# A graph-attention layer: every second tile of x is turned by a transposing DMA instead of by TensorE

## The chip, the cores and the metric

The kernel runs on one core of a Trainium2 chip. The metric is the device time of one execution in microseconds (us). Three runs of the kernel before gave 837.35, 839.0 and 839.17 us, median 839.0. One more execution was profiled; it took 838.9 us, of which the span from the first to the last instruction is 837.1.

## The reference

Eight graphs (B = 8) of N = 2048 nodes with D = 256 features go through one attention layer, a residual and a layer norm:

```
Wh = x @ W                                   # (8, 2048, 256)
s1, s2 = Wh @ a[:256], Wh @ a[256:]
e = leaky_relu(s1[:, :, None] + s2[:, None, :], 0.2)
e = where(adj > 0, e, -9e15)                 # adj: (8, 2048, 2048) int32
h = softmax(e, axis=-1) @ Wh
out = layernorm(x + h)                       # over the features, eps 1e-5
```

## The kernel before

x is cut into 128 tiles of 128 nodes (`STEPS`), 16 to a graph; four tiles are a group, and there are 32 groups. The main loop has one step for each tile s of output rows: TensorE multiplies the weights of 128 destination rows with the values of all 16 source tiles of the graph (`aggregate`, L478 and L479, fp16 matmuls of 512 and 256 columns), and the other engines finish the row before and prepare later ones. A step is named by its group G and its place c (0 to 3) in it, s = 4G + c. "Even" and "odd" are meant of s or of a tile's number n.

The projection of x runs sixteen tiles ahead of the aggregation. In step s, tile n = s + 16 is projected, and tile n + 1 is turned so that its features lie on the partitions:

- TensorE's `x_tile` (L463) turns the tile, two 128x128 fp32 transposes into a bank of `ps_x`;
- ScalarE's `x_high` (L593) copies the bank, scaled, into the upper fp16 half of `xT`;
- VectorE's `x_low` (L745) subtracts, and writes the lower fp16 half;
- one step later TensorE's `project` (L470) multiplies both halves with the fp16 halves of W, six matmuls of 258 columns into `ps_w`.

The first 16 tiles go the same way in `first_batch`. From a projection ScalarE (L601 to L606) and VectorE (L754) make the values v that `aggregate` reads, and ScalarE's and GpSimd's words make the weights.

The adjacency matrix comes in quads of 1 MB, one per step, into four places of `adj_q`. SP issues the next load into a place when ScalarE's `mask_quad` (L622) has read it, so each load is used four steps later. VectorE folds, packs and unpacks the masks (L821, L829, L840, L843); between the two TensorE turns the packed words (`code_pair`, L488, two transposes in every even step), and VectorE multiplies them into the weights (L852).

Each engine's order is written out by hand, and waits are on semaphores. SP's order in a group is: a load of x six groups ahead (`xg`, L315), the row s1r (L334, 256 KB), and in each step one adjacency load (L308); in c = 1 the x rows for the residual follow (`xr`, L346, 512 KB). The result (out_y, 512 KB a group) and the short row s_rows go out on ScalarE's queue. A wait in SP's order holds up everything behind it.

In each step TensorE waits for `xT_ok` (both halves of tile n are there), turns tile n + 1, waits for `lo_ok` (values of two tiles ago), projects tile n and then aggregates:

```
if at.xpose or at.proj:
    pe.wait_ge(xT_ok, n + 1)
if at.xpose:
    x_tile(n + 1)
if at.proj:
    pe.wait_ge(lo_ok, n - 1)
    project(c % 2)
```

Projections end with step 111; the last 16 steps only aggregate.

Of the kernel before, what the change touches and what calls it, by code (L numbers as in the profile page):

```python
# [67 lines left out]
def gat_kernel(nc, x, adj, W, a, out):  # L68
# [12 lines left out]
    STEPS = B * NT  # L81
    GROUPS = B * GN
    XS = 3
    assert GN == 4 and NT == 4 * TQ and GR == 512

    xf = x.rearrange("b n d -> (b n) d")
# [4 lines left out]
    with ExitStack() as ctx:  # L91
# [19 lines left out]
        xr = sb("xr", [P, 2, R, D])  # L111
        wt_hl = sb("wt_hl", [P, 2, KB, PM], F16)
        xT = sb("xT", [P, 2, 2, KB, P], F16)
        yb = sb("yb", [P, 2, R, D])
        dj = sb("dj", [P, 2])
        qc = sb("qc", [P, STEPS, 2])
# [51 lines left out]
        xT_ps = sem("xT_ps")  # L168
        xT_hi_ok = sem("xT_hi_ok")
        xT_ok = sem("xT_ok")  # L170
        wt_hi_ok = sem("wt_hi_ok")
        wt_lo_ok = sem("wt_lo_ok")
        wh_ps = sem("wh_ps")
# [94 lines left out]
        def x_home(X):  # L268
# [4 lines left out]
            slot, turn = (X, 1) if X < XS else ((X - 1) % XS, (X - 1) // XS + 1)  # L273
            return xg[:, slot], x_in[slot], turn * 16

        def wait(eng, s, value):
            if not isinstance(value, int) or value > 0:
                eng.wait_ge(s, value)
# [8 lines left out]
        @block.sync  # L287
        def _(sp):
            sp.dma_start(w_sb[:], W.rearrange("(c p) k -> p c k", p=P)).then_inc(w_in, 16)
            with nc.allow_non_contiguous_dma("512 words once"):  # L290
                sp.dma_start(a_sb[:], a.rearrange("(h c p) one -> p h (c one)", h=2, p=P)).then_inc(w_in, 16)

            def known(*values):


                for value in values:
                    if not isinstance(value, int):
                        sp.compute_val(value)

            def x_rows(X):  # L300
                return xf[bass.ds(X * GR, GR), :].rearrange("(c p) d -> p c d", p=P)

            def load_quad(X, c, masks):

                src = adjf[bass.ds(X * GR, GR), c * QC:(c + 1) * QC].rearrange("(p r) j -> p r j", r=R)
                known(src.offset * 4, masks)
                wait(sp, mask_ok, masks)
                sp.dma_start(adj_q[:, c], src).then_inc(adj_in[c], 16)  # L308

            def load_x(X):  # L310

                home, signal, _ = x_home(X)
                if X > XS:
                    sp.wait_ge(xT_ps, (X - (3 if X > 6 else 4)) * 4 + 4)
                sp.dma_start(home, x_rows(X)).then_inc(signal, 16)  # L315

            for X in range(4):
                load_x(X)
            for c in range(4):
                load_quad(0, c, 0)  # L320
            load_x(4)
            for c in range(3):
                load_quad(1, c, c + 1)

            def group(b, gp, gpar, par):
                G = b * GN + gp * 2 + gpar
                if G + 6 < GROUPS:
                    load_x(G + 6)
                if -1 <= G < GROUPS - 2:

                    src = s1_dram[bass.ds(G + 2, 1), :].broadcast_to([P, GR])
                    wait(sp, s1_out[gpar], 32 * b + 16 * gp + 32)
                    wait(sp, w_ok, G * 4 + 4)
                    sp.dma_start(s1r[:, gpar], src).then_inc(s1_in[gpar], 16)  # L334

                for c in range(4):
                    X, slot = (G + 2, 3) if c == 0 else (G + 3, c - 1)
                    if X < GROUPS:

                        load_quad(X, slot, G * 4 + c + 8)  # L340
                    if c == 1 and G < GROUPS - 1:

                        wait(sp, mean_ok, G * 4)
                        if G < 1:
                            sp.wait_ge(xT_ps, G * 4 + 16)
                        sp.dma_start(xr[:, (gpar + 1) % 2], x_rows(G + 1)).then_inc(xr_in[(gpar + 1) % 2], 16)  # L346

            group(-1, 1, 1, 1)
            run(group)

            def general():

                with sp.Fori(0, B) as b:
                    with sp.Fori(0, NT) as t:
                        k = b * NT + t
                        rows = xf[bass.ds(k * P, P), :]
                        known(k + 1, rows.offset * 4)
                        sp.wait_ge(g_xT_ps, k + 1)
                        sp.dma_start(g_x, rows).then_inc(g_x_in, 16)

                    row = g_s2_dram[bass.ds(b, 1), :]
                    known((b + 1) * NT + 1, row.offset * 4)
                    sp.wait_ge(g_wh_ok, (b + 1) * NT + 1)
                    with nc.allow_non_contiguous_dma("one word of a partition and tile"):
                        sp.dma_start(row.rearrange("o (t p) -> p (o t)", p=P), g_wh[:, :, NM + S2]).then_inc(g_s2_out, 16)
                    known((b + 1) * 16)
                    sp.wait_ge(g_s2_out, (b + 1) * 16)
                    sp.dma_start(g_s2, row.broadcast_to([P, N])).then_inc(g_s2_in, 16)
                    with sp.Fori(0, NT) as t:
                        k = b * NT + t  # L370
                        rows, arows, orows = xf[bass.ds(k * P, P), :], adjf[bass.ds(k * P, P), :], outf[bass.ds(k * P, P), :]
                        known(k + 1, rows.offset * 4, arows.offset * 4, orows.offset * 4)
                        sp.wait_ge(g_mask_ok, k + 1)
                        sp.dma_start(g_adj, arows).then_inc(g_adj_in, 16)
                        sp.wait_ge(g_res_ok, k + 1)
                        sp.dma_start(g_xr, rows).then_inc(g_xr_in, 16)
                        sp.wait_ge(g_y_ok, k + 1)
                        sp.dma_start(orows, g_out).then_inc(g_stored, 16)
                sp.wait_ge(g_stored, B * NT * 16 + 16)

            sp.wait_ge(verdict_ok, 1)
            with sp.If(sp.value_load(verdict[0:1, 0:1], min_val=0, max_val=1) != 0):
                general()
# [56 lines left out]
        def _(pe):  # L440
# [16 lines left out]
            def x_tile(n):  # L457

                home, signal, value = x_home(n // R)
                if n % R == 0:  # L460
                    pe.wait_ge(signal, value)
                for kb in range(KB):
                    mm = pe.transpose(ps_x[n % 2][:, kb * P:(kb + 1) * P], home[:, n % R, kb * P:(kb + 1) * P], ident[:])  # L463
                mm.then_inc(xT_ps, 1)

            def project(i):

                for kb in range(KB):
                    for xp, wp in PARTS:
                        mm = pe.matmul(ps_w[i][:, 0:PM], xT[:, i, xp, kb, :], wt_hl[:, wp, kb, :],  # L470
                                       start=(kb == 0 and xp + wp == 0), stop=(kb == KB - 1 and wp == 1))
                mm.then_inc(wh_ps, 1)

# [18 lines left out]
            def first_batch():  # L492
# [4 lines left out]
                for n in range(NT):  # L497
# [1 line left out]
                    if n + 2 <= NT:  # L499
                        x_tile(n + 2)  # L500
                    wait(pe, lo_ok, n - 1)
                    project(n % 2)
                    if n == 5:

                        pe.wait_ge(words_ok, 1)
# [9 lines left out]
            def group(b, gp, gpar, par):  # L515
                for c in range(4):
# [2 lines left out]
                    if at.split and c % 2 == 0 and s > 0:  # L519
                        code_pair(G * 2 + 2 + c // 2, c // 2, m)  # L520

                    if at.xpose or at.proj:
                        pe.wait_ge(xT_ok, n + 1)
                    if at.xpose:
                        x_tile(n + 1)
                    if at.proj:

                        pe.wait_ge(lo_ok, n - 1)
                        project(c % 2)
                    wait(pe, z_ok, s - 1)  # L530
                    for q in range(4):
                        if s == 0 and q == 3:
# [45 lines left out]
        def _(act):  # L578
# [9 lines left out]
            last.then_inc(wt_ok, 1)  # L588
            def x_high(n):

                act.wait_ge(xT_ps, n + 1)
                wait(act, wh_ps, n - 1)
                nc.scalar.activation(xT[:, n % 2, 0], ps_x[n % 2][:, 0:KB * P].rearrange("p (k o) -> p k o", k=KB),  # L593
                                     ACT.Copy, scale=XW_SCALE).then_inc(xT_hi_ok, 1)

            def values(n):

# [76 lines left out]
            def group(b, gp, gpar, par):  # L674
                for c in range(4):
                    at = At(b, gp, gpar, c, par)
                    s, n = at.s, at.s + 16
                    if s > 0:
                        upper_half(s - 1)
                    if at.xpose:  # L680
                        x_high(n + 1)
                    if c == 1 and at.s1_out:

                        wait(act, s1_in[1 - gpar], 32 * b + 16 * gp + 16 * ((gpar + 1) // 2) + 16)
# [31 lines left out]
        def _(dve):  # L716
# [24 lines left out]

            def x_low(n):

                dve.wait_ge(xT_hi_ok, n + 1)
                nc.vector.scalar_tensor_tensor(out=xT[:, n % 2, 1],  # L745
                                               in0=ps_x[n % 2][:, 0:KB * P].rearrange("p (k o) -> p k o", k=KB),
                                               scalar=XW_SCALE, in1=xT[:, n % 2, 0],
                                               op0=ALU.mult, op1=ALU.subtract).then_inc(xT_ok, 1)

            def value_low(n):  # L750

# [135 lines left out]
            def group(b, gp, gpar, par):  # L887
                for c in range(4):
# [5 lines left out]
                        fold(pair, pair % 2)  # L894
                    if rows.on:
                        rows.halves()
                    if at.xpose:
                        x_low(n + 1)
                    if rows.on:
                        rows.divisor()  # L900
                    if at.fold:
# [128 lines left out]
```

## Time and profile before

| | |
|---|---|
| profiled execution | 838.9 us |
| its span | 837.1 us |
| TensorE busy (PE) | 805.8 us, 96% |
| VectorE busy (DVE) | 757.9 us, 91% |
| ScalarE busy (ACT) | 628.2 us, 75% |
| GpSimd busy (POOL) | 195.6 us, 23% |
| granted TensorE clock, mean | 0.992 |
| moved by DMA | 194.06 MB, 232 GB/s |

Engines run side by side, so their busy times do not add up; what counts is whose work or whose wait ends last. A projection of the loop and the next one bound a step, and the chain that ended last shows what lies between them. The share of the DMA engines is the sum of the packets' times over 16 engines, so it can pass 1.0 where packets overlap. The time to landing of a DMA runs from its issue, so it holds what was queued ahead of it.

### The profile page before, as it was taken

Reading aid. Unit: us, or ns where it says so; the run is one execution under the profiler, and the core shown is the slowest. Engines: PE = TensorE matmul, PEld = TensorE weight load, DVE = VectorE, ACT = ScalarE, POOL = GpSimd, SP = SyncE. Lnnn points to the kernel's source line nnn. Section 1 sums busy time; section 2 is a strip of 40 time slices with the busy share of each in tenths; the row PEclk is TensorE's granted clock in tenths of the full one; section 3 lists DMA queues with packets and bytes.
Section 4 is the critical chain, followed back from the end, with each engine's and each line's share of the span. In section 5 each row is a group of like instructions: output and inputs, shape, how many; then the busy total and the mean of one; then the engine's idle time right before and its main releaser. Section 6 shows DMA issues by size and latency. Waiting matters only on the chain.

```text
span 837.1 us, 16211 instructions
## 1 busy us (share of the span) xinstructions
PE 805.8 (96%) x5266; PEld 523.8 (63%) x5266; DVE 757.9 (91%) x1759; ACT 628.2 (75%) x1160; POOL 195.6 (23%) x742
## 2 busy tenths in 40 slices
PE   5579999999999999999999999999999999999996
PEld 4446666666666666666666666666666666666663
DVE  4879999999999999999999999999999999999962
ACT  5677878878778787787887877878778788777622
POOL 0002222122222222222222222222222222222222
PEclk9899999999999999999999999999999999999999
DMA  9699999999898888988888898878888787788300
GB/s 312 208 201 295 244 234 235 269 272 266 236 220 249 235 264 265 259 217 213 260 251 261 266 238 232 238 227 262 264 262 234 211 224 239 239 253 241 124 26 26
DMA packets 139989, 194.06 MB, mean 232 GB/s; under 512 B 20992, under 2 KB 70400, under 8 KB 139904
## 3 DMA queue, kind: packets, MB, share of 16 engines
q1 hardware_dynamic: 106640, 176.18, 73.8%
q10 hardware_dynamic: 33264, 16.84, 7.0%
q8 instruction: 42, 0.69, 0.4%
q14 instruction: 43, 0.35, 0.2%
HBM read 176.16 MB, written 16.84 MB: 231 GB/s over the span
## 4 chain that ended last, share of the span: by engine, by line
PE 92%; DMA 2%; DVE 1%; ACT 1%; issue 0%; POOL 0%; SPq 0%; POOLq 0%; ACTq 0%; DVEq 0%
PE acc L478 52%; PE acc L479 26%; PE ps_w L470 9%; PE ps_x L463 3%; DMA xr<-in_x 2%; PE ps_c L488 2%; DVE w L852 0%; ACT mask L622 0%; DVE ps_e L843 0%; DVE mask L821 0%; DVE yb L795 0%; ACT sq L643 0%; PE ps_w L543 0%; POOL rs L429 0%; SPq L308 0%
## 5 line engine op out<-in xcount | busy, mean ns | idle before, releaser
L478 PE MATMUL acc<-v,w 128*128 128x512 f16 x2048 | 671.9, 379 | 0.5 <-DVE w L852 0.5
L479 PE MATMUL acc<-v,w 128*128 128x256 f16 x2048 | 558.0, 272 | 0.0
L852 DVE SCALAR_TENSOR_TENSOR w<-s1r,words,ps_e 128x512 f32<-128x512 f32 x512 | 348.4, 744 | 5.8 <-issue 0.4
L478 PEld LDWEIGHTS acc<-v,w 128*128 128x128 f16 x2048 | 200.2, 98 | 230.1 <-DVE w L852 0.7
L622 ACT ACTIVATE mask<-adj_q,consts 128x2048 uint8<-128x2048 int32 x126 | 326.5, 2591 | 10.8 <-DMA adj_q<-in_adj 9.5
L479 PEld LDWEIGHTS acc<-v,w 128*128 128x128 f16 x2048 | 200.3, 98 | 23.6
L636 ACT ACTIVATE upper<-acc 128x256 f32<-128x256 f32 x128 | 48.9, 382 | 118.3 <-PE acc L479 118.3
L470 PE MATMUL ps_w<-wt_hl,xT 128*128 128x258 f16 x768 | 110.5, 281 | 4.5 <-DVE v L754 4.4
L425 POOL TENSOR_SCALAR ve<-ssq 128x1 f32<-128x1 f32 x128 | 24.4, 190 | 333.4 <-ACT sq L643 333.4
L843 DVE TENSOR_SCALAR ps_e<-ps_c,bits 128x256 int32<-128x256 int32 x192 | 98.9, 546 | 0.0
L782 DVE TENSOR_TENSOR z<-acc,upper 128x256 f32<-128x256 f32 x128 | 54.3, 424 | 44.2 <-ACT upper L636 41.2
L470 PEld LDWEIGHTS ps_w<-wt_hl,xT 128*128 128x128 f16 x768 | 76.4, 100 | 16.3 <-DVE xT L745 3.9
L643 ACT ACTIVATE sq<-yb,nmu 128x256 f32<-128x256 f32 x128 | 64.5, 504 | 27.7 <-ACT yb L650 16.6
L650 ACT ACTIVATE yb<-yb,nb,rs 128x256 f32<-128x256 f32 x128 | 75.0, 586 | 1.3 <-POOL nb L432 1.3
L429 POOL TENSOR_TENSOR rs<-ve,consts 128x1 f32<-128x1 f32 x128 | 70.2, 549 | 18.9
L795 DVE SCALAR_TENSOR_TENSOR yb<-z,rd,xr 128x255 f32<-128x255 f32 x128 | 61.7, 482 | 4.8 <-DMA xr<-in_x 2.2
L754 DVE SCALAR_TENSOR_TENSOR v<-ps_w,dj,v 128x256 f16<-128x256 f32 x128 | 61.4, 479 | 3.4 <-ACT v L606 3.4
L418 POOL TENSOR_TENSOR tot<-sums,xr 128x1 f32<-128x1 f32 x128 | 24.3, 190 | 157.1 <-DVE yb L795 156.4
L606 ACT ACTIVATE v<-ps_w,dj 128x256 f16<-128x256 f32 x128 | 60.8, 475 | 0.0
L745 DVE SCALAR_TENSOR_TENSOR xT<-ps_x,xT 128x256 f16<-128x256 f32 x128 | 53.7, 420 | 6.4 <-ACT xT L593 5.7
L593 ACT ACTIVATE xT<-ps_x 128x256 f16<-128x256 f32 x128 | 48.6, 380 | 14.1 <-PE ps_w L470 10.9
L463 PE MATMUL ps_x<-ident,xg 128*128 128x128 f32 x248 | 49.0, 281 | 5.4 <-DVE xT L745 3.3
(66 smaller groups left out, 412.9 us busy)
## 6 DMA issues: line engine op xcount, KB each, us to landing
adj_q<-in_adj SPq DMA_DIRECT2D x128, 1024.0 KB, 12.1
xr<-in_x SPq DMA_DIRECT2D x33, 512.0 KB, 14.4
out_y<-yb ACTq DMA_DIRECT2D x32, 512.0 KB, 13.7
xg<-in_x SPq DMA_DIRECT2D x31, 512.0 KB, 10.1
s1r<-s_rows SPq DMA_DIRECT2D x31, 256.0 KB, 9.6
s_rows<-words ACTq DMA_DIRECT2D x31, 2.0 KB, 10.8
w_sb<-in_L_gnn_W SPq DMA_DIRECT2D x1, 256.0 KB, 2.8
a_sb<-in_L_gnn_a SPq DMA_DIRECT2D x1, 2.0 KB, 2.7
```

The lines of the kernel that those rows point to most:

```text
L429: nc.gpsimd.tensor_tensor(rs[:, i:i + 1], ve[:, slot, row:row + 1], consts[:, 1:2], ALU.pow).then_inc(pool_chain, 1)
L463: mm = pe.transpose(ps_x[n % 2][:, kb * P:(kb + 1) * P], home[:, n % R, kb * P:(kb + 1) * P], ident[:])
L470: mm = pe.matmul(ps_w[i][:, 0:PM], xT[:, i, xp, kb, :], wt_hl[:, wp, kb, :], start=(kb == 0 and xp + wp == 0), stop=(kb == KB - 1 and wp = ...
L478: pe.matmul(acc[c % 2][:], w_half[:, gpar, t, HIGH, rows], vt, start=(t == 0), stop=False)
L479: mm = pe.matmul(acc[c % 2][:, 0:D], w_half[:, gpar, t, LOW, rows], vt[:, 0:D], start=False, stop=(t == NT - 1))
L622: nc.scalar.activation(bytes_of[:, slot * QC * R:(slot + 1) * QC * R].rearrange("p (j r) -> p r j", r=R), adj_q[:, slot], ACT.Sign, bias=c ...
L643: nc.scalar.activation(sq[:], yb[:, slot, row], ACT.Square, bias=nmu[:, slot, row:row + 1], accum_out=ssq[:, slot, row:row + 1]).then_inc( ...
L650: nc.scalar.activation(yb[:, slot, row], yb[:, slot, row], ACT.Identity, bias=nb[:, i:i + 1], scale=rs[:, i:i + 1]).then_inc(o_ok, 1)
L754: nc.vector.scalar_tensor_tensor(out=vt[:, LO], in0=ps_w[i][:, NX:NX + D], scalar=dj[:, i:i + 1], in1=vt[:, HI], op0=ALU.mult, op1=ALU.sub ...
L795: nc.vector.scalar_tensor_tensor(out=yb[:, self.slot, self.c, 0:D1], in0=z[:, 0:D1], scalar=rd[:, i:i + 1], in1=xr[:, self.slot, self.c, 0 ...
L843: last = nc.vector.tensor_scalar(edge_words[:, i], codeT[:, c // 2], bits[:, k:k + 1], bits[:, 0:1], ALU.logical_shift_right, ALU.bitwise_and)
L852: last = nc.vector.scalar_tensor_tensor(out=w[:, slot, c * TQ + j], in0=s1r[:, slot], scalar=words[:, (first + c) * TQ + j, 1:2], in1=edge ...
```

## The change

From tile 21 on, every odd tile is turned by a DMA on SP's queue. Three steps before its projection, in the even step s = n - 19, ScalarE's `rows_high` writes the scaled rows as fp16 into `xs`, VectorE's `rows_low` writes the rest beside them, and SP issues a transposing DMA from `xs` (128 partitions of 512 halves) into `xTd`. Both have two slots. In these even steps `x_tile`, `x_high` and `x_low` are left out; TensorE waits for the DMA's semaphore ahead of the projection, in the odd step s = n - 16. Even tiles are turned as before. A loaded group of x is free for the next load when its last tile has been split (`xs_ok`), not turned.

```
+def by_dma(n):
+    return n >= XD and n % 2 == 1                      # XD = 21
+def turned(n):
+    return n + 1 if n < XD else XD + (n - XD + 1) // 2
+def dma_turn(n):
+    k = (n - XD) // 2
+    return k, k % 2, k // 2 * 16
...
 # SP, in each step, ahead of the adjacency load
+n = G * 4 + c + 19
+if by_dma(n) and n < STEPS:
+    k, i, landed = dma_turn(n)
+    sp.wait_ge(xs_ok, k + 1)
+    wait(sp, wh_ps, n - 3 if k > 1 else 0)
+    sp.dma_start_transpose(xTd[:, i].rearrange("p l k o -> p (l k) o"),
+                           xs[:, i].rearrange("p l d -> p (l d)")).then_inc(xd_in[i], 16)
...
 # TensorE
-if at.xpose or at.proj:
-    pe.wait_ge(xT_ok, n + 1)
-if at.xpose:
+if at.xpose and not by_dma(n + 1):
+    pe.wait_ge(xT_ok, turned(n + 1) - 2)
     x_tile(n + 1)
 if at.proj:
+    if by_dma(n):
+        pe.wait_ge(xd_in[dma_turn(n)[1]], dma_turn(n)[2] + 16)
+    else:
+        pe.wait_ge(xT_ok, turned(n))
...
 # ScalarE
+def rows_high(n):
+    home, signal, value = x_home(n // R)
+    k, i, landed = dma_turn(n)
+    act.wait_ge(signal, value)
+    wait(act, xd_in[i], landed)
+    nc.scalar.activation(xs[:, i, 0], home[:, n % R], ACT.Copy, scale=XW_SCALE).then_inc(xs_hi_ok, 1)
...
-if at.xpose:
+if at.xpose and not by_dma(n + 1):
     x_high(n + 1)
+if by_dma(n + 3) and n + 3 < STEPS:
+    rows_high(n + 3)
...
 # VectorE
+def rows_low(n):
+    k, i, landed = dma_turn(n)
+    dve.wait_ge(xs_hi_ok, k + 1)
+    nc.vector.scalar_tensor_tensor(out=xs[:, i, 1], in0=x_home(n // R)[0][:, n % R],
+                                   scalar=XW_SCALE, in1=xs[:, i, 0],
+                                   op0=ALU.mult, op1=ALU.subtract).then_inc(xs_ok, 1)
...
-if at.xpose:
+if at.xpose and not by_dma(n + 1):
     x_low(n + 1)
+if by_dma(n + 3) and n + 3 < STEPS:
+    rows_low(n + 3)
```

## Rows read from the trace of the kernel before

**Rows 1.** The page's sums by engine, and the chain that ended last, by line.
```profile
PE 805.8 (96%) x5266; PEld 523.8 (63%) x5266; DVE 757.9 (91%) x1759; ACT 628.2 (75%) x1160; POOL 195.6 (23%) x742
...
PE acc L478 52%; PE acc L479 26%; PE ps_w L470 9%; PE ps_x L463 3%; DMA xr<-in_x 2%; PE ps_c L488 2%; DVE w L852 0%; ACT mask L622 0%; DVE ps_e L843 0%; DVE mask L821 0%; DVE yb L795 0%; ACT sq L643 0%; PE ps_w L543 0%; POOL rs L429 0%; SPq L308 0%
```

**Rows 2.** Stages: length, busy PE, PEld, DVE, ACT, POOL, clock, DMA share, GB/s.
```profile
104.00:205.00 101.00, 101.00 (x670) 65.78 (x668) 96.16 (x221) 80.48 (x148) 25.06 (x93) 1.00 0.95 252
...
405.00:705.00 300.00, 300.00 (x1988) 195.62 (x1987) 284.31 (x655) 239.40 (x436) 73.45 (x278) 1.00 0.83 244
```

**Rows 3.** Chain that ended last, around 82 us and from 397 to 411: start, length.
```profile
82.13 0.66 PE ps_w L470 x6
...
397.62 0.22 PE ps_x L463 x2
397.84 0.66 PE ps_w L470 x6
...
403.92 0.66 PE ps_w L470 x6
...
409.78 0.22 PE ps_c L488 x2
...
410.22 0.66 PE ps_w L470 x6
```

**Rows 4.** The page's costliest groups: busy, mean ns, then idle before.
```profile
L636 ACT ACTIVATE upper<-acc 128x256 f32<-128x256 f32 x128 | 48.9, 382 | 118.3 <-PE acc L479 118.3
...
L650 ACT ACTIVATE yb<-yb,nb,rs 128x256 f32<-128x256 f32 x128 | 75.0, 586 | 1.3 <-POOL nb L432 1.3
...
L795 DVE SCALAR_TENSOR_TENSOR yb<-z,rd,xr 128x255 f32<-128x255 f32 x128 | 61.7, 482 | 4.8 <-DMA xr<-in_x 2.2
...
L745 DVE SCALAR_TENSOR_TENSOR xT<-ps_x,xT 128x256 f16<-128x256 f32 x128 | 53.7, 420 | 6.4 <-ACT xT L593 5.7
L593 ACT ACTIVATE xT<-ps_x 128x256 f16<-128x256 f32 x128 | 48.6, 380 | 14.1 <-PE ps_w L470 10.9
```

**Rows 5.** Timeline of SP's queue (63 to 87, 397 to 409 us) and of VectorE (411).
```profile
63.26 9.58 SPq L346 DMA_DIRECT2D xr<-in_x  x1
...
80.15 3.37 SPq L334 DMA_DIRECT2D s1r<-s_rows  x1
...
86.78 6.41 SPq L346 DMA_DIRECT2D xr<-in_x  x1
...
397.14 0.48 SPq L334 DMA_DIRECT2D s1r<-s_rows  x1
401.83 6.63 SPq L308 DMA_DIRECT2D adj_q<-in_adj  x2
...
408.50 0.62 SPq L346 DMA_DIRECT2D xr<-in_x  x1
...
410.67 0.42 DVE L745 SCALAR_TENSOR_TENSOR xT<-ps_x,xT 128x256 f16<-128x256 f32 x1
```

**Rows 6.** The page's DMA issues: count, size, median us from issue to landing.
```profile
adj_q<-in_adj SPq DMA_DIRECT2D x128, 1024.0 KB, 12.1
xr<-in_x SPq DMA_DIRECT2D x33, 512.0 KB, 14.4
...
s1r<-s_rows SPq DMA_DIRECT2D x31, 256.0 KB, 9.6
```

**Rows 7.** Landings of issues from 40 to 104 us: first xr, then s1r.
```profile
DMA to landing us min/median/max: 18.1/18.7/21.3
...
DMA to landing us min/median/max: 16.1/17.5/18.6
```

**Rows 8.** DMA: ScalarE's queue in 808 to 837 (and its issues), then 402 to 407.5.
```profile
q10 hardware_dynamic: 1056, 1.05, 10.2%
...
out_y<-yb ACTq DMA_DIRECT2D x2, 512.0 KB, 2.8
...
q10 hardware_dynamic: 231, 0.00, 2.4%
```

More of the change, by code:

```diff
@@ L83, in gat_kernel @@
     XS = 3
+    XD = 21
     assert GN == 4 and NT == 4 * TQ and GR == 512
@@ L113, in gat_kernel @@
         xT = sb("xT", [P, 2, 2, KB, P], F16)
+        xs = sb("xs", [P, 2, 2, D], F16)
+        xTd = sb("xTd", [P, 2, 2, KB, P], F16)
         yb = sb("yb", [P, 2, R, D])
@@ L170, in gat_kernel @@
         xT_ok = sem("xT_ok")
+        xs_hi_ok = sem("xs_hi_ok")
+        xs_ok = sem("xs_ok")
+        xd_in = [sem(f"xd_in{i}") for i in range(2)]
         wt_hi_ok = sem("wt_hi_ok")
@@ L313, in load_x @@
                 if X > XS:
-                    sp.wait_ge(xT_ps, (X - (3 if X > 6 else 4)) * 4 + 4)
+                    last = (X - (3 if X > 6 else 4)) * 4 + 3
+                    sp.wait_ge(xT_ps, turned(last))
+                    if by_dma(last):
+                        sp.wait_ge(xs_ok, dma_turn(last)[0] + 1)
                 sp.dma_start(home, x_rows(X)).then_inc(signal, 16)
@@ L462, in x_tile, with project @@
                 for kb in range(KB):
-                    mm = pe.transpose(ps_x[n % 2][:, kb * P:(kb + 1) * P], home[:, n % R, kb * P:(kb + 1) * P], ident[:])
+                    mm = pe.transpose(ps_x[turned(n) % 2][:, kb * P:(kb + 1) * P], home[:, n % R, kb * P:(kb + 1) * P], ident[:])
                 mm.then_inc(xT_ps, 1)
-            def project(i):
+            def project(n):
+                i = n % 2
+                turn = xTd[:, dma_turn(n)[1]] if by_dma(n) else xT[:, turned(n) % 2]
                 for kb in range(KB):
                     for xp, wp in PARTS:
-                        mm = pe.matmul(ps_w[i][:, 0:PM], xT[:, i, xp, kb, :], wt_hl[:, wp, kb, :],
+                        mm = pe.matmul(ps_w[i][:, 0:PM], turn[:, xp, kb, :], wt_hl[:, wp, kb, :],
                                        start=(kb == 0 and xp + wp == 0), stop=(kb == KB - 1 and wp == 1))
@@ L501, in first_batch @@
                     wait(pe, lo_ok, n - 1)
-                    project(n % 2)
+                    project(n)
                     if n == 5:
@@ L520, in group @@
                         code_pair(G * 2 + 2 + c // 2, c // 2, m)
-                    if at.xpose or at.proj:
-                        pe.wait_ge(xT_ok, n + 1)
-                    if at.xpose:
+                    if at.xpose and not by_dma(n + 1):
+                        pe.wait_ge(xT_ok, turned(n + 1) - 2)
                         x_tile(n + 1)
                     if at.proj:
+                        if by_dma(n):
+                            pe.wait_ge(xd_in[dma_turn(n)[1]], dma_turn(n)[2] + 16)
+                        else:
+                            pe.wait_ge(xT_ok, turned(n))
                         pe.wait_ge(lo_ok, n - 1)
-                        project(c % 2)
+                        project(n)
                     wait(pe, z_ok, s - 1)
@@ L589, in x_high @@
             def x_high(n):
-                act.wait_ge(xT_ps, n + 1)
-                wait(act, wh_ps, n - 1)
-                nc.scalar.activation(xT[:, n % 2, 0], ps_x[n % 2][:, 0:KB * P].rearrange("p (k o) -> p k o", k=KB),
+                t = turned(n)
+                act.wait_ge(xT_ps, t)
+                wait(act, wh_ps, n - 1 if n <= XD else n - 3)
+                nc.scalar.activation(xT[:, t % 2, 0], ps_x[t % 2][:, 0:KB * P].rearrange("p (k o) -> p k o", k=KB),
                                      ACT.Copy, scale=XW_SCALE).then_inc(xT_hi_ok, 1)
+            def rows_high(n):
[4 more added lines that the diff above has]
+                nc.scalar.activation(xs[:, i, 0], home[:, n % R], ACT.Copy, scale=XW_SCALE).then_inc(xs_hi_ok, 1)
             def values(n):
@@ L742, in x_low @@
             def x_low(n):
[L744 to L747, printed above, removed]
-                                               op0=ALU.mult, op1=ALU.subtract).then_inc(xT_ok, 1)
+                t = turned(n)
+                dve.wait_ge(xT_hi_ok, t)
+                nc.vector.scalar_tensor_tensor(out=xT[:, t % 2, 1],
+                                               in0=ps_x[t % 2][:, 0:KB * P].rearrange("p (k o) -> p k o", k=KB),
+                                               scalar=XW_SCALE, in1=xT[:, t % 2, 0],
+                                               op0=ALU.mult, op1=ALU.subtract).then_inc(xT_ok, 1)
+            def rows_low(n):
[4 more added lines that the diff above has]
+                                               op0=ALU.mult, op1=ALU.subtract).then_inc(xs_ok, 1)
             def value_low(n):
```

## The prediction

> **What bounds the kernel now.** I read the page's sums first, then busy time by stage, then the chain of waits between projections, then the queue of SP and the landings of its DMAs. The sums show TensorE at 96% of the span and VectorE at 91%; the chain that ended last is nearly all TensorE's own work, with L463, the turning of x, at 3% [rows 1]. By stage it is sharper: in 405 to 705 us TensorE is busy for all 300.00 us, VectorE for 284.31, ScalarE for 239.40, and the clock is at the higher of its two levels (1.00) [rows 2]. So in the loop nothing that TensorE does is hidden, and an instruction less on it is time gained until another engine or a DMA is late. The chain shows the beat: projections start at 397.84, 403.92 and 410.22, steps of 6.08 and 6.30 us [rows 3]. The longer one also has the two code transposes (L488, 0.22 us); both have the two x transposes (L463, 0.22 us). A group of four steps takes 24.76 us, and times of other groups follow by adding it.
>
> DMA is the second thing to look at. Its mean share is 0.83 in 405 to 705 us, but 0.95 in 104 to 205 [rows 2]. Early on SP itself is held: one xr load took 9.58 us to issue and the next 6.41, against 0.62 later [rows 5]; there xr lands after 18.1 to 21.3 us [rows 7], against a median of 14.4 over the run [rows 6].
>
> **What is removed.** The odd tiles from 21 to 127 are no longer turned by TensorE: 54 tiles of two 128x128 fp32 transposes. At 0.22 us a tile on the chain [rows 3] that is 54 x 0.22 = 11.9 us, all of it on the path, since TensorE has no gap to give back. A group shrinks by two tiles, to 24.32 us.
>
> **What is only moved.** For such a tile ScalarE's copy (380 ns) and VectorE's subtraction (420 ns) [rows 4] now read the loaded rows instead of PSUM. No row has exactly these. For ScalarE, other 128x256 activations take 382 ns from PSUM and 586 from SBUF [rows 4]; the change lies between -0.1 and +0.2 us in two steps, and I take +0.1, about the middle. ScalarE, at 80%, hides it. For VectorE the bounds are -0.1 and, by the 482 ns of L795, +0.06 [rows 4]; I take zero, as size and operation stay. Its 284.31 of 300 us are 23.46 of 24.76; of 24.32 they are 96.5%, and 97.0% with 0.06 twice more. It stays under TensorE, with 0.7 us a group to spare. ScalarE's new wait, for the slot of xs, is for a transpose that TensorE needed a step earlier; VectorE's, for ScalarE's copy, is as before.
>
> **What is added.** SP gets 54 DMAs of 128 KB, two a group, and a wait for VectorE's subtraction, which at c = 2 ends about where the old one ended, at 411.09 (410.67 + 0.42) [rows 5]. Behind it on SP stands the adjacency load, which waits for ScalarE's mask; by the load at 401.83 [rows 5] and two steps more it goes out at 414.2. So 3 us cover the wait and the issue of the transpose, which I price like other issues, 0.48 to 0.63 us, and at most like the held one, 9.58 [rows 5]. Held that long, a load goes some 7 us late; it lands in 12.1 us [rows 6] and is used nearly four steps, some 22 us, after its issue, so even this costs nothing late in the run.
>
> No row prices a transpose on the DMA engines. A tile's halves are 128 rows of 1 KB, or 512 pieces of 256 B if it goes by blocks of 128 columns. In the tail, 1056 packets of nearly all 1 KB took 10.2% of 16 engines in 29 us, 45 ns each; in 402 to 407.5 us, 231 packets of 4 bytes took 2.4% of 5.5 us, 9 ns each [rows 8]. So 128 rows are 128 x 45 / 16 = 0.4 us of all engines, 512 pieces between 0.3 and 1.4, and single halves 65,536 x 9 / 16 = 37. I take 0.9 us, the middle for the pieces, which in size lie between the two kinds of packet; the far end stays for a rival.
>
> The time to landing decides whether TensorE waits. At c = 2 the DMA is issued near 411.2 and needed at c = 1 of the next group, 403.92 + 24.76 = 428.68, less the 0.45 us saved on the way: 17.0 us. Ahead of it is xr, issued at 408.50 [rows 5] and landing 14.4 later, at 422.9 [rows 6]; with 0.9 the transpose lands at 423.8, 4.4 us early. At c = 0 it is behind s1r, issued at 397.14 and landing 9.6 later: 407.6 with its own time, and needed at c = 3, near 416. Late in the run both are hidden.
>
> Early they are not. The xr of 63.26 [rows 5] lands 21.3 later [rows 7], at 84.6; the first transpose (tile 21, c = 2 of the first group) is issued behind it, and its projection starts at 82.13 [rows 3]: 84.6 + 0.9 - 82.1 = 3.4 us late. The next is behind the s1r of 80.15 [rows 5], which takes 17.5 [rows 7]: 98.6 against a projection at 82.13 + 12.38 + 3.4 = 97.9, 0.7 late. The third is behind the xr of 86.78 [rows 5], landing 18.7 later [rows 7] at 105.5: 106.4 against 106.9 + 4.1, in time. The two transposes of a group also add 1.8 us to queues that are 0.95 busy until 205 us [rows 2]; here I expect no more than TensorE's saving to be lost. I take 4 us given back in all, between 0 (a stalled TensorE lets the queues drain) and 10 (most of the saving).
>
> **Sum.** 838.9 (the profiled execution, of which 837.1 is its span) - 11.9 + 4 = 831.0. The median of the runs is 839.0, so the profile stands for them. The likeliest case's own range is 827 (nothing given back) to 834.
>
> **A rule to weigh.** The rows give 0.3 to 1.4 us for 512 pieces [rows 8]. The Trainium skill (VectorE: DVE Perf Modes, section "The three transpose paths") lists 1309 ns for one 128x128 bf16 block by DMA, against 390 ns on TensorE; four in turn would be an estimate of 5.2 us, and no row here shows a transposing DMA. As a latency that fits into the 17 us and leaves the sum; if it held all engines, the sum would be near 1005 us. Against it the skill says (Advanced Engine Details and Errata, section "X-Bar Transpose (TRN2)") that "TRN2 transpose DMAs are as fast as regular DMAs", by which the sum stays as it is.
>
> **Rivals.**
> *The transposes saturate the DMA engines (slower).* At 0.83, loads and stores take 20.6 of a group's 24.76 us [rows 2]. If a transpose takes X us of every engine, the group is DMA-bound and slower than before from 20.6 + 2X > 24.76, so X = 2.1 us. At X = 2.5 a group takes 25.6, and 27 groups lose 23 us: 862. For it speaks that early on the queue is so full that SP is held; against it, that a 512 KB store alone lands in 2.8 us [rows 8], so a quarter of its bytes should not hold the engines for nearly as long. Chance 0.18.
> *The same with 5 us of every engine a transpose*, one block after another: 20.6 + 10 = 30.6, 27 x 5.8 = 158 us more, 997. Chance 0.04; this is the first rule above taken as occupancy. By single halves, 37 us each, it would be 2 ms more, and nothing speaks for that.
> *The early part eats more.* At a share of 0.95, 23.5 us of a group are taken until 205 us [rows 2]; with 1.4 us a transpose it needs 26.3 instead of 24.32, and some five groups lose 10 us before the loads' slack is counted, which saves a part: 834 to 837. Chance 0.12.
> *No gain (same).* VectorE is idle for 1.3 us of a group. If these are waits that cannot shrink, such as one for ScalarE at the head of each step, the beat stays at 24.76 and the time at 839. Against it: those waits follow TensorE's own end of a row, which comes earlier too. With an early loss of all 11.9 us, chance 0.08.
> That the transposes stay on TensorE is no rival: the code skips them for these tiles.
>
> **How the numbers follow.** Forecast 0.58 and early loss 0.12, faster; 0.08 the same; 0.22 slower. A measurement of this kernel can't tell 0.2%, 1.7 us, from no change, and a little of the early loss may end there or beyond: faster 0.69, same 0.08, slower 0.23. The range runs from 826.5, where all is gained, over early loss and no change to 847, where X is 2.2 us; it leaves out most of the saturation.
>
> **What would show it.** L463 should count 108 transposes fewer, and projections should come every 6.08 us in both kinds of step from about 200 us on. TensorE's waits for the transposing DMA should be a few us in all, before 205 us. VectorE should be near 97% busy in the loop. Wrong would be: such waits in every group, ScalarE waiting for adjacency loads late in the run, or transposes that land over 17 us after their issue there.

## The result and the profile after

The changed kernel takes 878.96 us (median of four runs, 872.80 to 890.43) against 838.17 beside it: a ratio of 1.0466, interval 1.0439 to 1.0493, so 4.7% slower. The forecast was 831.0, and 847 at most. A run more than 1.5% above the fastest of its kernel counts as disturbed and is left out of the ratios, here the one of 890.43. The profiled execution took 872.8 us, 870.9 of them its span, at a mean granted clock of 0.979 (0.992 before).

The page of the kernel after: busy time by engine; the queue of SP (packets, MB, share of 16 engines' span); the chain that ended last by line, first for [rows 1].

```profile
PE 805.7 (93%) x5158; PEld 514.9 (59%) x5158; DVE 753.1 (86%) x1759; ACT 625.2 (72%) x1160; POOL 204.3 (23%) x742
...
q1 hardware_dynamic: 136016, 183.26, 94.5%
...
PE acc L511 30%; DMA xTd<-xs 25%; PE acc L512 15%; PE ps_w L503 6%; SPq L366 3%; SPq L329 3%; SPq L339 3%; ACT mask L667 3%; SPq L358 2%; PE ps_c L521 1%; PE ps_x L494 1%; SPq L377 1%; DVE w L908 0%; ACT dj L646 0%; DVE z L838 0%
```

TensorE has 108 matmuls fewer, as it should (5266 before), but it is busy for 93% of a longer span. The chain, nearly all TensorE's before, is now a quarter the transposing DMA, and SP's own issues (SPq) are in it. Before, the same queue carried 106640 packets and 73.8%:

```profile
q1 hardware_dynamic: 106640, 176.18, 73.8%
```

That is 617.8 us of 837.1, and after 823.0 of 870.9: 205 us more for 54 transposes of 128 KB, 3.8 us each. A packet's time can hold waiting, as a stretch below shows (share 2.35 at 43 GB/s), so this is how long the transposes and all that they slow occupy the queue, not what a transpose needs.

Stages after: length, busy PE, PEld, DVE, ACT, POOL, clock, DMA share, GB/s. The first two answer to [rows 2]; the others are short stretches in the loop.

```profile
104.00:205.00 101.00, 97.00 (x629) 62.18 (x628) 89.36 (x211) 75.55 (x141) 25.57 (x90) 0.98 1.13 237
405.00:705.00 300.00, 285.20 (x1849) 182.39 (x1847) 268.43 (x623) 225.75 (x418) 74.56 (x266) 0.99 1.15 244
419.00:423.00 4.00, 4.00 (x29) 2.65 (x28) 3.96 (x11) 3.58 (x6) 1.07 (x5) 1.00 1.04 379
427.00:431.00 4.00, 4.00 (x26) 2.39 (x25) 4.00 (x12) 3.35 (x4) 0.80 (x4) 1.00 2.35 43
424.50:434.00 9.50, 7.04 (x47) 4.41 (x45) 9.02 (x25) 5.96 (x13) 2.63 (x8) 1.00 1.42 55
434.00:440.00 6.00, 5.25 (x24) 2.94 (x25) 3.42 (x6) 4.17 (x7) 0.87 (x5) 0.72 1.05 384
```

TensorE has lost 14.8 of 300 us in a stage where it had lost none. The share rose from 0.83 to 1.15, and the rate stayed at 244 GB/s. The short rows show what happens in between: at 419 to 423 loads move at 379 GB/s, and at 427 to 431, with a transpose on its way, the packets' times add up to a share of 2.35 while only 43 GB/s move. Over 9.5 us in a row, nearly until this transpose lands at 434.70, the mean is 55 GB/s; behind it the loads are back at 384.

Waits after: engine, buffer and line, releaser: us in all, times, longest. First TensorE's for the transposes, then SP's.

```profile
PE ps_w L503 <- DMA xTd<-xs: 35.7, 15, 4.8
```

```profile
SPq L329 <- ACT mask L667: 182.0, 66, 8.9
...
SPq L366 <- DVE xs L802: 37.7, 23, 1.8
```

The rows of `xs`: engine, shortest, median and longest ns, first and last start; then the time to landing, which this view has for 27 of the 54 transposes, those of c = 2.

```profile
L639 ACT ACTIVATE xs<-xg x54: 407/408/417, 63.1 to 748.7; 128x256 f16<-128x256 f32 x54
L802 DVE SCALAR_TENSOR_TENSOR xs<-xg,xs x54: 412/415/430, 65.7 to 749.2; 128x256 f16<-128x256 f32 x54
L366 SPq DMA_TRANSPOSE xTd<-xs x54: 1232/3423/11403, 67.2 to 752.4; - x54
...
DMA to landing us min/median/max: 12.9/15.4/17.0
```

The moved work is as cheap as forecast (408 against 380 ns on ScalarE, 415 against 420 on VectorE [rows 4]). But each transpose holds SP for 1.2 to 11.4 us, median 3.4. SP's queue over one group, to be read with [rows 5] (start, us held):

```profile
402.17 5.82 SPq L366 DMA_TRANSPOSE xTd<-xs  x1
408.03 6.23 SPq L329 DMA_DIRECT2D adj_q<-in_adj  x2
414.36 1.75 SPq L339 DMA_DIRECT2D xg<-in_x  x1
416.23 1.21 SPq L358 DMA_DIRECT2D s1r<-s_rows  x1
417.88 3.00 SPq L366 DMA_TRANSPOSE xTd<-xs  x1
...
429.54 8.04 SPq L366 DMA_TRANSPOSE xTd<-xs  x1
```

The row with x2 is two adjacency loads and a wait between them. The transpose of c = 0 should follow that of c = 2 two steps (12.4 us) later; it goes out after 15.7, at 417.88. The second load, SP's wait ahead of it (405 to 418 us), and the split of the rows of c = 0:

```profile
SPq L329 <- ACT mask L667: 1.5, 1, 1.5
```

```profile
411.20 3.06 SPq L329 DMA_DIRECT2D adj_q<-in_adj  x1
```

```profile
413.88 0.41 DVE L802 SCALAR_TENSOR_TENSOR xs<-xg,xs 128x256 f16<-128x256 f32 x1
```

So SP had got over the hold of c = 2, as it waited for ScalarE's mask again. The rows of c = 0 were ready at 414.29, and the transpose went out 3.6 us later, because SP was held by the load, xg and s1r ahead of it (3.06, 1.75 and 1.21 us). In other groups the hold of c = 2 itself is on the chain that ended last (start, length):

```profile
222.01 11.40 SPq L366
```

The same chain has the landing of the transpose of 417.88, and TensorE's timeline the projection that waited for it:

```profile
417.88 16.82 DMA xTd<-xs
```

```profile
434.75 0.83 PE L503 MATMUL ps_w<-wt_hl,xTd 128*128 128x258 f16 x6 [3.21 <-DMA xTd<-xs]
```

It landed at 434.70, and TensorE had stood for 3.21 us. The transposes that TensorE waits for are mostly those of c = 0, through the whole run: 13 of them stand on the chain that ended last, with 15.78 to 18.29 us from issue to landing.

### The profile page after: what moved, and what is told of

The parts are those of the page before. It is cut to its first block, busy times and chain, and to the rows that moved or that the text cites. A ratio compares the mean times of both kernels' runs of the same rounds, so it can differ in the third digit from the quotient of the medians.

```text
span 870.9 us, 16234 instructions
## 1 busy us (share of the span) xinstructions
PE 805.7 (93%) x5158; PEld 514.9 (59%) x5158; DVE 753.1 (86%) x1759; ACT 625.2 (72%) x1160; POOL 204.3 (23%) x742
## 4 chain that ended last, share of the span: by engine, by line
PE 52%; DMA 25%; SPq 12%; ACT 3%; DVE 1%; issue 1%; POOL 0%; POOLq 0%
PE acc L511 30%; DMA xTd<-xs 25%; PE acc L512 15%; PE ps_w L503 6%; SPq L366 3%; SPq L329 3%; SPq L339 3%; ACT mask L667 3%; SPq L358 2%; PE ps_c L521 1%; PE ps_x L494 1%; SPq L377 1%; DVE w L908 0%; ACT dj L646 0%; DVE z L838 0%
## 5 line engine op out<-in xcount | busy, mean ns | idle before, releaser
L503 PE MATMUL ps_w<-wt_hl,xTd 128*128 128x258 f16 x324 | 47.0, 283 | 35.7 <-DMA xTd<-xs 35.7
L646 ACT ACTIVATE dj<-ps_w,consts 128x1 f32<-128x1 f32 x128 | 33.4, 261 | 62.6 <-PE ps_w L503 62.5
L503 PE MATMUL ps_w<-wt_hl,xT 128*128 128x258 f16 x444 | 66.7, 289 | 4.5 <-DVE v L810 4.5
L503 PEld LDWEIGHTS ps_w<-wt_hl,xTd 128*128 128x128 f16 x324 | 31.0, 100 | 43.4 <-DMA xTd<-xs 39.4
L503 PEld LDWEIGHTS ps_w<-wt_hl,xT 128*128 128x128 f16 x444 | 45.2, 103 | 13.0 <-DVE xT L793 3.9
## 6 DMA issues: line engine op xcount, KB each, us to landing
xg<-in_x SPq DMA_DIRECT2D x31, 512.0 KB, 11.9
xTd<-xs SPq DMA_TRANSPOSE x54, 15.4
```

What stands on the lines that cost most here:

```text
L503: mm = pe.matmul(ps_w[i][:, 0:PM], turn[:, xp, kb, :], wt_hl[:, wp, kb, :], start=(kb == 0 and xp + wp == 0), stop=(kb == KB - 1 and wp == 1))
```

## The experiments

Two theories stood at first. By A it is a matter of time alone: SP is held, transposes go out late, and TensorE waits for them; a longer lead would mend it. By B the transposes load the DMA engines so much that the group's traffic no longer fits; then a longer lead only moves the wait elsewhere. Later runs ask what in B costs: the transpose by itself, its number, or its company.

### e3_copy: the same DMA, without the turning

```
-sp.dma_start_transpose(xTd[:, i]..., xs[:, i].rearrange("p l d -> p (l d)"))
+sp.dma_start(xTd[:, i, :, :, 0:P]..., xs[:, i].rearrange("p l (k o) -> p (l k) o", k=KB))
```

> The changed kernel with a plain DMA copy of the same bytes, in 256 B pieces, in the place of each transpose (so the projections of these tiles use rows that are not turned, and their numbers differ). If the bytes and pieces alone delay the queue (theory C), 860 or more, as with the transposes. If it is the transposing itself (A or B alike), the copy is cheap, SP is held under 1 us, TensorE does not wait: 826 to 832.

The projections of these tiles use rows that are not turned. 828.22 us, ratio 0.9898 (0.9860 to 0.9935). Its page and its middle stage:

```profile
PE 795.6 (97%) x5158; PEld 513.1 (62%) x5158; DVE 753.1 (91%) x1759; ACT 624.2 (76%) x1160; POOL 206.3 (25%) x742
...
q1 hardware_dynamic: 135152, 183.26, 79.9%
...
xTd<-xs SPq DMA_DIRECT2D x54, 128.0 KB, 13.1
```

```profile
405.00:705.00 300.00, 300.00 (x1975) 193.74 (x1973) 287.14 (x668) 241.45 (x443) 81.04 (x285) 1.00 0.94 257
```

With the same places, waits, bytes and (within 1%) packets, the gain is there: 837.35 - 11.9 would be 825.5, and 828.2 was measured. A copy takes 79.9% of 824.4 less 617.8, divided by 54: 0.76 us of the engines. So the loss comes with the turning. Against the kernel after, whose span is 46.5 us longer, TensorE idles 36.4 us less (span less busy: 28.8 against 65.2), nearly the 35.7 us of waits for transposes, and is busy for 10.1 us less with the same 5158 instructions, at a clock of 0.986 against 0.979.

### e4_alone: the transposes alone, beside the kernel before

```
+sp.wait_ge(xT_ok, min(n - 1, STEPS))
+wait(sp, xd_in[i], landed)
+sp.dma_start_transpose(xTd[:, i]..., xs...)      # 54 of them, read by nobody; TensorE turns every tile
```

> The kernel before, with the 54 transposes added at the same places of SP's queue, from a constant tile, and nothing that reads their result; TensorE still turns every tile. A: only the projection that waits is hurt, so 838 to 841. B: loads come late and ScalarE or VectorE wait for them: 855 to 885.

880.38 us, ratio 1.0496 (1.0466 to 1.0527), 43 us more. Nobody waits for these transposes; ScalarE waits for the loads instead:

```profile
ACT mask L635 <- DMA adj_q<-in_adj: 177.0, 73, 5.0
```

The adjacency loads take 18.0 us to land (12.1 before [rows 6]). Saving TensorE's turns or not gives nearly the same time, 879 and 880: TensorE's work no longer sets it.

### e1_lead5: five steps ahead, with four slots

```
-n = G * 4 + c + 19
+n = G * 4 + c + 21                               # by_dma(n + 5), four slots of xs and xTd
```

> Tiles are split and their transposes issued five steps ahead instead of three, with four slots of xs and xTd. Theory A (lateness: SP is held by the c = 2 transpose for some 9 us, so the c = 0 one goes out late and lands 15 us after its issue, just past its need): two steps more are 12 us, TensorE's 35.7 us of waits go, and the 11.9 us appear: 826 to 832. Theory B (the transposes take so much of the 16 DMA engines that the loop is bound by them): more lead only shifts the waits, 860 to 875.

881.08 us, ratio 1.0488 (1.0445 to 1.0531): nothing regained, and above the range that I gave for B. TensorE's wait for transposes is gone from the list of waits, and this one has come:

```profile
ACT mask L667 <- DMA adj_q<-in_adj: 160.6, 63, 6.9
```

A falls as the whole cause: the wait changed its place, and the time stayed.

### e7_act: the transposes on ScalarE's queue

```
+act.wait_ge(xs_ok, k + 1)
+act.dma_start_transpose(xTd[:, i]..., xs[:, i]...)   # ahead of mask_quad; SP issues none
```

> The changed kernel with the transposes issued on ScalarE's queue, which has only the stores and short rows in it, ahead of its mask; SP issues none and is not held. If SP being held is the cause (A), 826 to 835, as far as ScalarE's issue stays short. If the engines' rings have to come together (B2), the loads on SP's rings are stopped by it as before: 860 to 885. If the rings come together quickly as this queue has nothing ahead, in between.

893.65 us, ratio 1.0669 (1.0619 to 1.0719), above all that I had expected. SP is free of the transposes, and loads are late all the same; ScalarE now pays for the issuing, too:

```profile
ACT mask L660 <- issue: 89.9, 31, 8.0
ACT mask L660 <- DMA adj_q<-in_adj: 79.8, 34, 7.1
```

This speaks against A, but less strictly than e1_lead5: my expectation for A asked that ScalarE's issuing stay short, and ScalarE stood 89.9 us for it, which also delays the masks that free the places of the loads.

### e2_c0: only every fourth tile, three steps ahead

```
-return n >= XD and n % 2 == 1
+return n >= XD and n % 4 == 3                    # 27 transposes, all issued at c = 0
```

> Only every fourth tile (n = 23, 27, ..., issued at c = 0) goes by DMA, 27 instead of 54; three steps ahead as in the changed kernel. A: without the c = 2 transpose SP is free, c = 0 is held some 3 us and lands in about 15 of 17 us: 27 x 0.22 = 5.9 us are gained, 832 to 835. B: half the occupation is still more than TensorE saves: 842 to 855.

862.98 us, ratio 1.0288 (1.0228 to 1.0349). Half the transposes, and still 25.6 us lost, more than either theory gave. Adjacency loads are in time (ScalarE waits 1.0 us for them); but seven projections wait, and the landings, of which this view has 14 of 27, spread widely:

```profile
PE ps_w L503 <- DMA xTd<-xs: 23.6, 7, 7.7
```

```profile
DMA to landing us min/median/max: 6.3/9.0/19.1
```

So with three steps of lead lateness has a price of its own. The median one of the 14 is early by far, and a few very late ones decide. e10_27x1 below has as many transposes at the same places, waits for none of them, and loses next to nothing.

### e5_tail: a transpose by itself

```
+for i in range(4): turn(i); sp.wait_ge(xd_in[i], 16)      # at the end of SP's queue
+for i in range(4): copy(i); sp.wait_ge(xc_in[i], 16)
+for i in range(4): turn(i)                                # four in a row, then four copies
```

> The kernel before, and at the end of SP's program, where only the stores still run: four transposes of a constant tile one by one (each waited for), four plain copies of the same bytes in 256 B pieces one by one, then four transposes and four copies without waits between them. Theory B1 (a transpose by itself occupies the engines for long): several us of landing more than the copy, and 4 in a row some 4 us or more apart in all. Theory B2 (it is cheap by itself and costs only among other traffic, as all 16 rings have to come together for it): within about 1 us of a copy's landing of some 2.5 us, 0.5 to 1 us each in a row. The time of the whole kernel stays near 838.

The kernel takes 837.19 us with them. SP's queue near the end of the run, where one load of xr, ahead of the first transpose, is left (one by one, then four in a row), and the landings of the transposes:

```profile
787.12 10.57 SPq L359 DMA_TRANSPOSE xTd<-xs  x4
799.78 7.56 SPq L363 DMA_DIRECT2D xc<-xs  x4
809.03 5.55 SPq L359 DMA_TRANSPOSE xTd<-xs  x4
816.07 3.75 SPq L363 DMA_DIRECT2D xc<-xs  x4
```

```profile
DMA to landing us min/median/max: 2.3/2.9/4.4
```

One by one a transpose takes (799.78 - 787.12) / 4 = 3.2 us and a copy (809.03 - 799.78) / 4 = 2.3; in a row, (816.07 - 809.03) / 4 = 1.8 us a transpose. By itself it is little worse than a copy, although four in a row took more than the 0.5 to 1 us each that I expected, and it holds SP for 1.2 us, not 3.4. The price arises with other traffic.

### e11_among: among evenly streaming loads

```
+for i in range(4): load(i); copy(i)              # loads of 1 MB, at the end of SP's queue
+for i in range(4): load(i); turn(i)
+for i in range(4): load(i)
```

> The kernel before, and when its last mask is made, on SP: four adjacency loads of 1 MB with a plain copy of 128 KB behind each; then, when all have landed, four loads with a transpose behind each; then four loads alone. Nothing else but single stores is on the engines. If a transpose costs some 3 us of the engines among any traffic: 12 us more for its four than for the loads alone, against some 3 for the copies. If only loads that are slowed by stores in the loop make the 16 engines wait for each other: 1 us each or less, as for the copies.

The stages with copies, with transposes and with loads alone (columns as above):

```profile
789.00:806.00 17.00, 17.00 (x108) 10.28 (x106) 15.64 (x36) 5.12 (x14) 4.28 (x17) 1.00 0.94 321
807.00:826.00 19.00, 19.00 (x118) 11.29 (x116) 3.39 (x14) 5.01 (x14) 5.36 (x21) 1.00 1.06 277
827.00:841.00 14.00, 0.59 (x2) 0.50 (x2) 2.38 (x12) 1.20 (x3) 1.31 (x5) 0.63 0.96 337
```

SP starts the four loads with transposes at 806.14 and the loads alone at 826.20, when the former have landed: 20.1 us. The last load alone is issued near 828.1 and lands 13.5 us later: 15.4 us for the loads alone. So a transpose adds 4.7 / 4 = 1.2 us. The four loads with copies took from 787.00 to 806.14, 19.1 us: a copy adds 0.9 us at most, as a load of xr was still under way. Here, too, a transpose costs far less than in the loop. The difference is not in large loads as such.

### e6_27x2 and e10_27x1: half as many, of double size, and half the bytes

```
-if n >= 21 and n % 2 == 1 and n < STEPS:          # of e4_alone
+if n >= 21 and n % 4 == 3 and n < STEPS:          # 27 transposes: of 256 KB in e6, of 128 KB in e10
```

> The kernel before with transposes that nobody reads, as in the run with 54 of 128 KB (880.4 us, 43 more than before), but 27 of 256 KB, issued at c = 0: the same bytes in half as many DMAs. B1 (cost by bytes or pieces): again about +43, 875 to 885. B2 (cost by DMA, for bringing the rings together): about half, 855 to 864.

> The kernel before with 27 transposes of 128 KB that nobody reads, issued at c = 0 as in the run with 27 of 256 KB (859.9 us, 22.7 more than before). If each DMA costs the same whatever its size: again about +20 to 23, 857 to 861. If the cost goes with the bytes, and what the queues have free hides the first part: +11 or less, 837 to 849.

e6: 859.94 us, ratio 1.0262 (1.0238 to 1.0287), 22.7 us more. e10: 838.17, ratio 1.0034 (1.0002 to 1.0065), 1.0 us more by the medians; seven of its ten runs lie between 836.99 and 838.48, three between 843.35 and 847.51. e6 alone looked like a price for each DMA, half the DMAs costing half; e10 overturned that, since 27 of 128 KB cost next to nothing. The stage of e10:

```profile
405.00:705.00 300.00, 300.00 (x1989) 195.65 (x1987) 283.84 (x653) 238.15 (x436) 77.16 (x277) 1.00 1.14 250
```

TensorE is busy throughout. So there is a threshold: up to some load the transposes go into free time of the queues, and only what is beyond it costs. It is not the same in each group, as two stages of e6 show:

```profile
205.00:405.00 200.00, 200.00 (x1326) 130.39 (x1325) 189.03 (x436) 159.30 (x290) 49.20 (x187) 1.00 1.11 255
405.00:705.00 300.00, 290.49 (x1908) 188.01 (x1906) 269.69 (x624) 224.02 (x420) 75.21 (x266) 0.99 1.09 245
```

With the same transposes, TensorE loses nothing in the first and 9.5 us in the second. The share, in e10 at 1.14 nearly that of the kernel after, does not tell which side a kernel is on.

### e8_c0lead5: every fourth tile, five steps ahead

```
+return n >= XD and n % 4 == 1                     # 27 transposes, issued at c = 0 for a projection five steps later
```

> Every fourth tile by DMA (27, issued at c = 0), but split and issued five steps ahead instead of three, so that a transpose has some 29 us to land. In the run with every fourth tile and three steps TensorE waited 23.6 us for late ones (863.0 us). If only their lateness costs: those waits go and 27 x 0.22 = 5.9 us are gained, 831 to 834. If the transposes take the loads' time on the engines: ScalarE waits for adjacency loads, 840 to 858.

Eleven runs lie between 831.19 and 866.83 us, median 844.87; nineteen runs of the kernel before beside them lie between 836.61 and 839.42, median 837.13. The ratio, 0.9982 (0.9949 to 1.0015), rests on the five lowest runs, up to 841.16; the spread is the finding here, and it came with this kernel. The lowest, 831.2, is what the removed turns give: 27 x 0.22 = 5.9, 837.1 - 5.9 = 831.2. The profiled execution is the highest, one that the ratio leaves out, so it shows where such a run loses time and not what the others do. ScalarE waits in it:

```profile
ACT mask L667 <- DMA adj_q<-in_adj: 122.3, 48, 5.4
```

I read this as a kernel at the edge, which goes through without loss or falls behind. What tips it was not found.

### e9_drained: transposing only on an emptied queue

```
 sp.wait_ge(xs_ok, k + 1)
+wait(sp, s1_in[gpar], 32 * b + 16 * gp + 32)      # e8; the load issued just ahead has landed
```

> As the run with every fourth tile and five steps ahead, but SP waits for the landing of s1r, the load issued just ahead, before it issues the transpose, so that SP's rings are empty when the 16 engines have to come together for it. If the cost is their coming together behind loads of unequal progress (B2): the stop is short and a known 2 to 3 us a group, which the queue's free time covers, 831 to 836, and less than the run without that wait. If not: the empty queue is lost on top, 850 to 870.

944.69 us, ratio 1.1265 (1.1207 to 1.1324), a clear miss of what I expected. SP's wait, the landings, and the middle stage:

```profile
SPq L299 <- DMA s1r<-s_rows: 453.9, 26, 20.5
```

```profile
DMA to landing us min/median/max: 2.3/2.3/4.2
```

```profile
405.00:705.00 300.00, 265.73 (x1665) 167.79 (x1666) 241.46 (x560) 195.25 (x371) 67.60 (x235) 0.96 0.85 210
```

On an emptied queue the transposes land in 2.3 us, in the middle of the loop as in the tail, and the share is back at 0.85. So it is the loads in flight on SP's queue that make them slow. But SP stands 17.5 us a group for it (453.9 / 26), and the loads that it issues late cost far more: ScalarE waits 248.4 us for them.

### e12_eighth: as much as fits

```
+return n >= XD and n % 8 == 5                     # 14 transposes, at c = 0 of every second group, five steps ahead
```

> Every eighth tile by DMA (14: n = 21, 29, ..., issued at c = 0 of every second group), five steps ahead. If the transposes cost nothing as long as the queues have room for them: 14 x 0.22 = 3.1 us are gained on every run, 833 to 835. If each costs by itself: 838 or more, or runs as uneven as with every fourth tile (831 to 867).

834.10 us (eight runs, 833.93 to 836.18) against 836.98, ratio 0.9965 (0.9952 to 0.9977): faster than both kernels, by 0.35% against the one before. 14 x 0.22 = 3.1 us should be saved, and 2.9 are.

```profile
405.00:705.00 300.00, 300.00 (x1988) 195.47 (x1986) 284.80 (x656) 238.89 (x438) 75.74 (x279) 1.00 1.01 248
```

## Why the prediction was wrong

**What bounds the kernel, and the saving: right.** Turns taken from TensorE are time gained as long as nothing else is late: 11.9 us were forecast for 54 tiles, and e3_copy, with the same program but for the turning, gained 9.1 by the medians and 12.7 from span to span (837.1 to 824.4). With copies, the 4 us that I took off for the early stage are then between nothing and 2.8. e8 at its best and e12 give 0.22 and 0.21 us a tile.

**The moved work: right.** 408 and 415 ns, within the bounds; VectorE, at 287.14 of 300 us in e3, stays under TensorE.

**The price of a transpose: wrong, and this decides.** I took 0.9 us, from the price of packets of 1 KB and 4 bytes, as if a transpose were a copy of its pieces. For the copy that was sound (0.76 measured). For the turning it is not, among the loop's traffic. My own rival says what it is: a group needs 20.6 + 2X. By the medians, the kernel after has 40.8 us more in 27 groups, so a group takes 26.3 us and X is 2.8; e4_alone gives 26.4 and 2.9; e6, with 0.84 us more a group for one DMA of 256 KB, 5.0, or 2.5 for 128 KB. All are past the 2.1 us from which the rival decides. With X = 2.8 one transpose a group makes 23.4, less than the 24.76 of the beat, and most runs of e10 were indeed free. So the rival's direction and its threshold were right; its chance of 0.18 was too low, and the range that stopped at 847 too narrow. That a transpose takes every engine for X is not shown: X is an effective size from times, an average over groups that lost much and groups that lost nothing (e6). The 862 of X = 2.5 was still too low for the kernel after. X does not cover e9, which paid for an emptied queue, nor e2, which paid for lateness, nor the median of e8, which should have been free.

The argument against the rival was a 512 KB store that landed in 2.8 us [rows 8]. It came from the tail, with nothing beside it, and the transpose does as well there (2.9 us in e5). It told nothing of the loop. The rows that would have warned me were at hand in the loop's landings: there, 256 KB took 9.6 us [rows 6], with what was queued ahead.

**The rules weighed.** The sentence of the Trainium skill (Advanced Engine Details and Errata, "X-Bar Transpose (TRN2)") by which transposes are as fast as regular DMAs agrees roughly with e5 (2.9 against 2.3 us to landing) and not with the loop (3.8 against 0.76 us of the engines). The 1309 ns a block in the Trainium skill (VectorE: DVE Perf Modes, "The three transpose paths"), taken as occupancy, was the estimate of 5.2 us a transpose and a time near 1005 us; no run came near to that, as four transposes in a row took 1.8 us each, but of the two it pointed to the right side.

**"Late in the run both are hidden", and SP's issue: wrong.** I priced the issue at 0.48 to 0.63 us and had the transpose of c = 0 go out right behind s1r and land 10 us later. I followed only the adjacency load behind a held transpose, and not the next transposes. Around 417.88 the load, xg and s1r ahead of c = 0 held SP past the moment at which its rows were ready, and elsewhere the hold of c = 2 did (11.40 us at 222.01); 16.82 us to landing then made TensorE wait 3.21. My test for this, waits in every group, came close: 15 waits in 27 groups. My other, landings over 17 us, showed it too, late in the run as well; the view with a longest of 17.0 has only those of c = 2, and four of the 13 of c = 0 on the chain are past 17, the longest being

```profile
364.40 18.29 DMA xTd<-xs
```

This step is real but does not carry the loss by itself, as e1_lead5 shows, where it is gone and the time stays.

**The clock: missing from the sum.** TensorE's waits come with a lower granted clock (0.979 against 0.986), and the same 5158 instructions took 10.1 us more than in e3_copy. Right behind the wait of 3.21 us, in 434 to 440, the clock was 0.72 on average, a mean of its two levels, 1.2 and 2.4 GHz, where the stretches before it had 1.00. The sum counted waits alone.

**What stays open.** Why a transpose costs 2.5 to 2.9 us in the loop and 1.2 among even loads. The loop mixes large loads with the stores and short rows, and the stretch with 43 GB/s at a share of 2.35 looks as if the engines waited for one another. That the 16 of them have to come together for a transpose, as theory B2 in the expectations puts it, is an inference, and no run here separates it.

## What to carry to other kernels

Before work is moved to a kind of DMA that the trace doesn't show, put it, unread, beside the old kernel at the same places (e4_alone): its time alone and its bytes say little of what it does to the traffic. Free time of the queues hides such transfers up to a threshold and not beyond, so 54 cost 43 us and 27 next to nothing in most runs. With 27 whose results are needed, e2_c0 paid for lateness and e8_c0lead5 ran anywhere from 831 to 867; move as much as fits, with some reserve, as e12_eighth does. When a longer lead makes one wait vanish and the time stays, look for the wait that took its place before the lead is called useless.

## What the runs showed of the hardware

A transposing DMA of 128 KB holds the sequencer that issues it for 1.2 us alone and up to 11.4 us (median 3.4) in the loop, and on ScalarE's queue up to 7.8; a copy of the same bytes and pieces took 0.63 us when it was not held. The mean share of the DMA engines, which I read as how full they are, can be 1.14 in a kernel that loses nothing (e10) and 1.07 in one that loses 43 us (e4: its row below), so it is no measure of saturation once transposes are among the packets; TensorE's busy time in the same rows, 300.00 against 279.83 us, tells the two apart.

```profile
405.00:705.00 300.00, 279.83 (x1834) 179.49 (x1833) 258.06 (x598) 211.43 (x402) 72.51 (x254) 1.00 1.07 232
```
